# Where the score maxima stand around a step's weighted sums: one piece before, the others behind

## What was changed

In the plan of the pieces, the first half of a step's items (rounded up) stood between the next step's scores and the weighted sums, the rest behind the sums. Now one item stands ahead of the weighted sums and all others stand behind them. The items of a step are its pieces and, in some steps, a turning of the maxima ("rows") or of the outputs ("out"). In layer 0 the four pieces of a step were placed two and two, and are now placed one and three. The order of the items among themselves, their number and their banks stay.

```diff
                         if u and s == 2:
                             items.append(("out", u - 1, 1))
-                        cut = (len(items) + 1) // 2
+                        cut = min(1, len(items))
                         self.early[t], self.late[t] = items[:cut], items[cut:]
```

## The computation

```python
x = x + _L0_attn_a_ref(_layernorm(x), ...)   # softmax(q k^T / sqrt(8) + alibi) v, then out_w
x = x + _L0_ffn_ref(_layernorm(x), ...)      # W_exp, butterfly, gelu, butterfly, W_con
x = x + _L0_attn_b_ref(_layernorm(x), ...)   # causal softmax(rope(q) rope(k)^T / sqrt(8)) v, then Wc
x = x + _L0_ffn_ref(_layernorm(x), ...)
```

## Where the time went without the edit

| | before |
|---|---|
| median of 3 runs (lowest to highest) | 1751.51 us (1747.87 to 1757.97) |
| profiled execution, time | 1752.07 us |
| its span | 1750.2 us |
| TensorE (PE) busy | 1570.1 us, 90% |
| VectorE (DVE) busy | 1218.0 us, 70% |
| ScalarE (ACT) busy | 952.0 us, 54% |
| GpSimd (POOL) busy | 248.2 us, 14% |
| chain that ended last | PE 70%, DVE 17%, DMA queue of SyncE 6%, ACT 4% |

### Its profile

One profiled execution on the slowest core, in us unless ns is written; L12 is line 12 of the kernel. 1 busy time (PEld: TensorE's weight loads), 2 busy tenths in 40 slices (PEclk: granted clock), 3 DMA queues, 4 the chain that ended last, 5 costly groups with the idle time before them and its releaser, 6 DMA issues.

```text
span 1750.2 us, 31157 instructions
## 1 busy us (share of the span) xinstructions
PE 1570.1 (90%) x12796; PEld 783.0 (45%) x12796; DVE 1218.0 (70%) x2573; ACT 952.0 (54%) x1146; POOL 248.2 (14%) x282
## 2 busy tenths in 40 slices
PE   3504999999999999999999999999999999999996
PEld 1303444444444444544444444555455555555534
DVE  3301978887788877888877886677767756775731
ACT  1300066666566665566655667545655655555563
POOL 2300997500100001100010000110000000000001
PEclk8655599999999999999999999999999989999998
DMA  8612113100010000100001000011001000000000
GB/s 153 233 67 82 48 51 97 63 27 26 13 63 27 23 19 24 61 20 22 19 24 53 34 28 32 31 62 41 36 23 47 37 33 28 33 35 25 9 2 12
DMA packets 32286, 77.03 MB, mean 44 GB/s; under 512 B 4769, under 2 KB 16305, under 8 KB 27617
## 3 DMA queue, kind: packets, MB, share of 16 engines
q1 hardware_dynamic: 29360, 65.08, 11.0%
q0 software_dynamic: 2784, 9.96, 1.8%
HBM read 55.10 MB, written 20.01 MB: 43 GB/s over the span
## 4 chain that ended last, share of the span: by engine, by line
PE 70%; DVE 17%; SPq 6%; ACT 4%; issue 3%; DMA 1%; POOL 0%; POOLq 0%; DVEq 0%; ACTq 0%
PE PS L586 19%; PE PS L617 18%; PE PS L564 10%; DVE MX L793 9%; PE PS L547 8%; PE PS L659 4%; PE PS L600 3%; PE PS L665 3%; ACT WORK L700 3%; PE PS L670 2%; SPq L892 2%; DVE MXB L793 2%; DVE WORK L335 2%; SPq L1008 1%; DVE STATS L324 1%
## 5 line engine op out<-in xcount | busy, mean ns | idle before, releaser
L700 ACT ACTIVATE WORK<-PS 128x1024 f32<-128x1024 f32 (+3 forms) x896 | 787.1, 931 | 543.4 <-PE PS L547 360.1
L793 DVE TENSOR_REDUCE MX<-PS 128x1 f32<-128x512 f32 x1024 | 643.0, 683 | 195.6 <-PE PS L547 140.0
L617 PE MATMUL PS<-KA,QA 50*128 50x512 f32 (+3 forms) x1792 | 590.9, 469 | 25.0 <-DVE MX L793 11.4
L793 DVE TENSOR_REDUCE MXB<-PS 128x1 f32<-128x512 f32 (+3 forms) x768 | 387.5, 551 | 158.0 <-PE PS L547 100.4
L617 PEld LDWEIGHTS PS<-KA,QA 50*128 50x128 f32 x1792 | 263.1, 191 | 428.4 <-issue 199.2
L586 PE MATMUL PS<-WORK,V 128*9 128x512 f32 (+3 forms) x3584 | 433.9, 556 | 0.1
L564 PE MATMUL PS<-QA,KA 50*128 50x512 f32 (+3 forms) x1792 | 339.9, 421 | 17.7 <-ACT WORK L700 17.2
L564 PEld LDWEIGHTS PS<-QA,KA 50*128 50x128 f32 x1792 | 166.3, 188 | 94.9 <-ACT WORK L700 52.0
L864 POOL TENSOR_TENSOR RS<-VE,HALF 128x4 f32<-128x4 f32 x24 | 24.4, 1017 | 1100.5 <-DVE VE L331 1100.5
L547 PE MATMUL PS<-MASK,HALVES 64*128 64x128 bf16 x2048 | 178.2, 223 | 0.0
L547 PE MATMUL PS<-DIST,HALVES 64*128 64x128 bf16 x2048 | 170.4, 226 | 0.0
(11 more groups left out here) (81 smaller groups left out, 710.8 us busy)
## 6 DMA issues: line engine op xcount, KB each, us to landing
QA<-qs SPq DMA_DIRECT2D x128, 128.0 KB
KA<-ks SPq DMA_DIRECT2D x64, 256.0 KB
qs<-SPL SPq DMA_DIRECT2D x16, 512.0 KB, 2.7
ks<-SPL SPq DMA_DIRECT2D x16, 512.0 KB, 3.7
WORK<-in_up_w POOLq DMA_DIRECT2D x9, 512.0 KB, 4.0
WORK<-in_down_w POOLq DMA_DIRECT2D x9, 512.0 KB, 6.0
X<-in_x SPq DMA_DIRECT2D x4, 512.0 KB, 7.0
QA<-MT SPq DMA_DIRECT2D x128, 8.0 KB, 1.8
```

What stands on the lines that cost most here:

```text
L617: mm = pe.matmul(bank_[:, 0:width], QA[rows, g, pair, qt * P:(qt + 1) * P], KA[rows, g, pair, half * CH:half * CH + width], start=True, st ...
L700: nc.scalar.activation(PR[:, t % 2, 2 * pair:2 * pair + 2, lo:CH], score_banks(n)[:, :, lo:CH], ACT.Exp).then_inc(A.exp_done, 1)
L793: nc.vector.tensor_reduce(to, bank_[:, 0:width], AX_X, ALU.max).then_inc(free, 1)
```

## Timing with the edit

The kernel now needs 3.8% more time.

The changed kernel takes 1817.62 us (median of 4 runs, 1815.38 to 1823.02) against 1750.16 us before (4 runs, 1747.87 to 1757.97). The ratio is 1.0382, 95% interval 1.0342 to 1.0422: slower by 3.8%, about 67 us, outside the predicted 1738 to 1768 us.

What follows compares the result with a forecast made beforehand. The prediction took TensorE to set the pace, with only 7 to 13 us of gaps per 300 us stage. Its terms, 1751.5 - 6 + 6 + 2, gave about 1753 us, with 1738 to 1768 us in 8 cases of 10.

Steps and rivals of the forecast that it cites:

- TensorE sets the pace: In two 300 us stages of the two layers TensorE is busy 292.64 and 287.02 us, leaving only 7 to 13 us gaps.
- The tightest bank wait has about 0.5 us of slack in either order: At the three side banks: an estimate that the closest wait has about 0.5 us to spare, before and after the change.
- the forecast of no change: Whole kernel: about 1753 us against 1751.5; chance 0.45 of staying within 0.5%.
- three pieces ahead of a long side item keep VectorE busy and return about 6 us: Ahead of projections and feed-forward, VectorE idles less: up to 0.3 us at some 16 to 32 places, about 6 us gained.
- four or five pieces of layer 1 in a row cost 0.2 us at some 32 places, 6 us: Layer 1 steps with five or six narrow pieces send four or five in a row through three banks, losing 6 us.
- The strongest way to the other side: Runs of pieces delay TensorE 0.1 us in nearly all 192 layer 1 steps and layer 0 chunk steps: 1772 us; slower, 0.30.
- no packing gain: Between two weighted sums TensorE still issues four pieces and four score matmuls, alternating row halves the same way: no gain expected.

## Looking back

### Why the prediction was wrong

The main cause is a wait for a bank that the change laid bare. Pieces and side work go round three banks of PSUM; anything that needs one is a bank user here. With three of them directly behind the weighted sums, the fourth has to wait until the first is done with its bank. Where the first is a piece, that is until VectorE has reduced it: in the step of a turned output the fourth user starts 2.26 us after the sums began, 1.28 us after that piece was issued, and the next scores, which need no such bank, wait in the queue behind it. At full clock the 151 stretches between two steps' sums that have such a fourth user behind the sums lost 86.7 us, and all others gained 29.8. Two kernels show that it is this place, and neither the uneven split nor the number of bank users between two sums. With three items ahead of the sums and the others behind, the split is as uneven and the number is that of the changed kernel in 440 of 447 stretches, and the kernel took 1757.12 us beside 1757.61 before. With none ahead, so that every plain step (four pieces and nothing else) has its fourth user ahead of the scores, it took 1987.15 us beside 1753.40, where this theory had said 1980 us and a cost by each moved item 1885 us.

- "TensorE sets the pace": wrong, and the root of the rest. Its busy share of 90% held hidden waits, as matmul records run some 0.16 us past the moment at which the next could start. With the reduction of a piece cut from 683 to 286 ns, the kernel before took 1626.39 us instead of 1757.61 with the same matmuls.
- "The tightest bank wait has about 0.5 us of slack in either order": this is the step that failed. There is no slack: in all 108 plain steps of layer 0 at full clock in the kernel before, the fourth piece starts 0.05 us after VectorE has ended the reduction that it waits for. In plain steps the scores stand ahead of that wait before and after the change, and there the forecast of no change held (196 stretches with at most three users behind and no fewer in all than before lost 5.7 us together). Where the change put a fourth user ahead of the scores, the wait was added to the step.
- That three pieces ahead of a long side item keep VectorE busy and return about 6 us: the wrong way round. The side item itself is the fourth user. Before, it was mostly the second or third and filled the time until the first bank came free. The 118 stretches with four or more users behind the sums that are not all pieces lost 72.6 us, 0.61 us each.
- That four or five pieces of layer 1 in a row cost 0.2 us at some 32 places, 6 us: the right place, but mis-sized. There are 31 such stretches at full clock, and they lost 13.3 us, 0.43 us each. The strongest way to the other side named such waits too, but at 0.1 us each, 1772 us in all. What the forecast left out on the side of gains is that the stretches with fewer bank users than before got shorter, 35.5 us over 73.
- That there is no packing gain: held, and no packing loss either, as the kernel with three ahead shows.

The clock is a smaller part. Between the first and last sums the kernel before spent 47 us at the 1.2 GHz level and the changed one 65. Against like stretches at full clock such time cost about 0.4 us per us before and 0.5 in the changed kernel, so the 18 us more are some 7 to 10 of the 67 us; an estimate from one trace of each.

What stays open: two kernels that put the fourth and later bank users behind the next scores took 1834.81 us and, with the 16 expanding steps left as in the change, 1822.14 us, where 1765 and 1788 had been expected. At full clock the first gained 18 us over the changed kernel and the second 17, but they spent 154 and 123 us at the lower clock. So the cost of the place is shown by what makes it worse and by what avoids it with three ahead. A repair that only moves the fourth user behind the scores gives back part of it, 0.24 us in each of 129 stretches outside the expanding steps in the first. Why not more, and why the clock fell more often, is not shown.

### What to carry to other kernels

With n banks in turn, look at user n + 1 behind the first: from the issue of the first, it can start only after fill, drain and release together (here 1.28 us). Work without such a bank (here scores of 0.7 us and sums of 1.0 us) hides that wait where it stands ahead of user n + 1. Here it paid to spread the users, one or two behind the sums and two or three behind the scores (1757 us both ways). Three in a row behind the sums with the fourth behind the scores was not enough where side work followed (1834.81 and 1822.14 us). Test which engine sets the pace by shortening one engine's instruction, rather than by busy shares.

### What the runs showed of the hardware

In the changed kernel the clock fell seven times between the first and the last sums, each time after a stretch in which PE was less busy than it mostly is. One of them, the 19 us ahead of the fall and the 13.6 us after it:

```profile
926.00:945.10 19.10, 16.18 (x121) 9.58 (x116) 14.32 (x41) 6.52 (x8) 3.28 (x3) 1.00 0.03 13
```

```profile
945.20:958.80 13.60, 13.48 (x47) 5.80 (x48) 7.55 (x15) 5.03 (x6) 1.27 (x1) 0.50 0.01 1
```

PE was busy for 16.18 of 19.10 us, 85%, at 1.00, and then had 0.50 granted; ahead of all seven falls it was busy for 83 to 89% of as long a stretch, where half of all such stretches are above 95%. The kernels whose waits were cut by the shorter reduction spent only 6.5 us of their steps at the lower clock. But in the kernel before three of six falls came after stretches with 92 to 94%, and the one with none ahead waited most and spent 76 us there, fewer than the 154 of the one with at most three behind. So waits don't explain the falls alone.

The two halves of TensorE's rows run matmuls side by side, and not quite in the order of the program. In the step of the kernel with none ahead shown above, the first two pieces, on different halves, start within 0.01 us of each other, and the third, on the half of the first, 0.34 us after it. And in 65 of 139 plain steps of layer 0 at full clock in the changed kernel, a matmul of the scores starts ahead of the third piece, which uses the other half and stands before it in the program (in one of them 1.33 and 1.42 us after the sums began).
